# Context blocks 3+1 over two slots, and a new order of prologue, attention start and statistics in a macaron layer

### What does this kernel compute?

```python
x = x + 0.5 * ffn(layernorm(x))      # f = 0 in the kernel
x = x + mha(layernorm(x))            # 16 heads of width 8
x = x + 0.5 * ffn(layernorm(x))      # f = 1, the same weights
```

```python
v   = sum_e gate_v[e] * (x @ v_w[h, e])            # per head h
ctx = softmax(q @ k.T / sqrt(128)) @ v             # 512 x 512 scores
out = sum_h sum_e gate_o[e] * (ctx @ o_w[h, e])
```

### What was edited?

1. Context blocks 0, 1 and 2 go into slot k = 1 and block 3 into k = 2, in both feed-forward phases.
2. Prologue, DVE: the low part of `mh` goes behind the gates; the reciprocal for the output gates is cut in four, one behind each of slots -3 to 0; plus one signals `one_added`. POOL: the first weight split comes behind the bias rows and `one_added`, the second behind `gates_in`; the split of `wqs`, `wks` goes to slot 72. The first query product goes from slot -3 to -1. 22 idle products in place of 36.
3. The low part of the second half of the value weights (heads 2 to 7) goes from DVE to POOL, slot k = 3.
4. In slots 125 to 134 of f = 0 the attention steps come ahead of the slot's outputs and context, on every engine.
5. Statistics for f = 1 begin at step 156 (160), its transposes at 172 (170), logits at 178 (176), ranking at 200 (198).

```diff
+FIRST_QUERY = (-1, -V_AHEAD)
-IDLE_PRODUCTS = 36
-CONTEXT_BLOCKS = ((), (0, 1), (2, 3), ())
+IDLE_PRODUCTS = 22
+CONTEXT_BLOCKS = ((), (0, 1, 2), (3,), ())
-AGAIN, TURN_AGAIN, LOGITS_AGAIN, RANK_AGAIN = 160, 170, 176, 198
+AGAIN, TURN_AGAIN, LOGITS_AGAIN, RANK_AGAIN = 156, 172, 178, 200
...
         s += STEPS_BESIDE.get(at, 0)
+        if at in STEPS_BESIDE:
+            order.append((3, at))
...
-                    if t == -V_AHEAD:
+                    if t == FIRST_QUERY[f]:
                         query(0)
...
-                    if 0 <= t - O_BEHIND < TILES:
-                        outputs(t - O_BEHIND, 0)
-                        outputs(t - O_BEHIND, 1)
-                    for c in CONTEXT_BLOCKS[k] if 1 <= g <= HEADS else ():
-                        context(g - 1, c)
+                    if not (f == 0 and t in STEPS_BESIDE):
+                        ending(t)
...
+                    if f == 0 and t <= 0:
+                        own.link(v.reciprocal(left[:, t + V_AHEAD, 0:HE], xn[:, t + V_AHEAD, HE:]))
...
-                    if f == 0 and k >= 2 and 0 <= g < H - 2:
-                        split_values(g + 2, k - 2)
+                    if f == 0 and k == 2 and 0 <= g < H - 2:
+                        split_values(g + 2, 0)
...
-            split_values(0)
             pool.wait_ge(small_in, SMALL)
...
-            split_values(1)
-            pool.wait_ge(mha_hi, 1)
-            for w, whole in ((wqs, wqf), (wks, wkf)):
-                g_.tensor_tensor(w[:, 1, :], whole[:], w[:, 0, :].bitcast(F32), ALU.subtract)
+            pool.wait_ge(one_added, 1)
+            split_values(0)
...
             pick_first(0, best_masked, best_picked)
+            pool.wait_ge(gates_in, 1)
+            split_values(1)
...
+                    if f == 0 and k == 3 and 0 <= g < H - 2:
+                        split_second(g + 2)
```

More of the change, by code:

```diff
@@ L749, in keep_clock, with ending @@
                         mm(cb[:], xhl[0][:, 0, 0:P], wv[:, 0, 0, 0:G, :], start=True, stop=True)
+                def ending(t):
+                    g, k = t // QT, t % QT
+                    if 0 <= t - O_BEHIND < TILES:
+                        outputs(t - O_BEHIND, 0)
+                        outputs(t - O_BEHIND, 1)
+                    for c in CONTEXT_BLOCKS[k] if 1 <= g <= HEADS else ():
+                        context(g - 1, c)
                 def slot(t):
-                    if t == -V_AHEAD:
+                    if t == FIRST_QUERY[f]:
                         query(0)
@@ L1060, in outputs, with ending @@
                     last.then_inc(o_act, 1)
+                def ending(t):
+                    g, k = t // QT, t % QT
+                    if 0 <= t - O_BEHIND < TILES:
+                        outputs(t - O_BEHIND)
+                    if k == 2 and 1 <= g <= HEADS:
+                        context(g - 1)
                 def slot(t):
-                    if t == -V_AHEAD:
+                    if t == FIRST_QUERY[f]:
                         query(0)
@@ L1095, in slot @@
                         split_values(g + 2, halves[k - 1])
[L1096 to L1101, removed]
+                    if not (f == 0 and t in STEPS_BESIDE):
+                        ending(t)
+                return slot, ending
             def mha():
@@ L1309, in _ @@
             dve.wait_ge(lg_exp, 1)
-            own.link(v.tensor_scalar_add(pr, pr, 1.0))
+            v.tensor_scalar_add(pr, pr, 1.0).then_inc(one_added, 1)
+            dve.wait_ge(one_added, 1)
             own.link(v.reciprocal(xn[:, :, 0:HE], xn[:, :, 0:HE]))
+            for s in range(PICKS):
+                first_pick(0, s, best_masked)
+            dve.wait_ge(setup_copied, 1)
+            v.tensor_copy(rsb[:, 0:H], tb[:, 3 * P:3 * P + 1].to_broadcast([P, H]))
+            own.link(v.tensor_scalar_mul(rsb[:, H:2 * H], tb[:, 3 * P:3 * P + 1].to_broadcast([P, H]), 0.5))
+            v.tensor_copy(tick[:], tick[:]).then_inc(route_copied, 1)
+            first_weights(0, best_picked, gates_in)
             for h in range(2):
@@ L1316, in _ @@
                     .then_inc(mh_lo, 1)
[L1317 to L1321, removed]
-            own.link(v.tensor_scalar_mul(rsb[:, H:2 * H], tb[:, 3 * P:3 * P + 1].to_broadcast([P, H]), 0.5))
-            v.tensor_copy(tick[:], tick[:]).then_inc(route_copied, 1)
-            first_weights(0, best_picked, gates_in)
             dve.wait_ge(x_rest, 16)
@@ L1465, in slot @@
                         prepare_early(QT * h + k)
-                    if 0 <= t - O_BEHIND < TILES:
-                        outputs(t - O_BEHIND)
-                    if k == 2 and 1 <= g <= HEADS:
-                        context(g - 1)
+                    if not (f == 0 and t in STEPS_BESIDE):
+                        ending(t)
+                    if f == 0 and t <= 0:
+                        own.link(v.reciprocal(left[:, t + V_AHEAD, 0:HE], xn[:, t + V_AHEAD, HE:]))
                     if f == 0 and 0 <= t < len(FIRST_PICKS):
@@ L1617, in clear_attention @@
             def clear_attention():
+                pool.wait_ge(mha_hi, 1)
+                for w, whole in ((wqs, wqf), (wks, wkf)):
+                    g_.tensor_tensor(w[:, 1, :], whole[:], w[:, 0, :].bitcast(F32), ALU.subtract)
                 pool.wait_ge(setup_copied, 1)
```

36 lines of the change are left out of this document (23 added, 13 removed).

### What did one profiled run look like?

One profiled execution on the slowest core, in us unless ns is written; L12 is line 12 of the kernel. 1 busy time (PEld: TensorE's weight loads), 2 busy tenths in 40 slices (PEclk: granted clock), 3 DMA queues, 4 the chain that ended last, 5 costly groups with the idle time before them and its releaser, 6 DMA issues.

```text
span 1528.8 us, 25886 instructions
## 1 busy us (share of the span) xinstructions
PE 1469.9 (96%) x7263; PEld 1104.6 (72%) x7263; DVE 1277.4 (84%) x3381; ACT 1206.7 (79%) x3603; POOL 988.5 (65%) x1752
## 2 busy tenths in 40 slices
PE   7899999999999999979989999999999999999997
PEld 5677888888888788743333358887888788888885
DVE  6999889988988877788878848988898889888875
ACT  4788888888888888738887888888888788888885
POOL 4588877777777677652351236777677767776665
PEclk9999999999999999999999999999999999999999
DMA  6234533322243225302211013333233333333321
GB/s 201 85 126 149 193 138 111 111 110 104 105 141 108 102 105 207 116 23 71 93 59 56 15 69 125 111 111 110 96 109 109 110 116 111 111 111 117 111 83 35
DMA packets 50837, 163.48 MB, mean 107 GB/s; under 512 B 3460, under 2 KB 26630, under 8 KB 34310
## 3 DMA queue, kind: packets, MB, share of 16 engines
q1 hardware_dynamic: 50694, 161.82, 30.2%
HBM read 136.64 MB, written 25.17 MB: 106 GB/s over the span
## 4 chain that ended last, share of the span: by engine, by line
PE 47%; DVE 6%; ACT 2%; issue 1%; POOL 1%; POOLq 0%; ACTq 0%; DVEq 0%
PE bank L535 10%; PE bank L536 10%; PE bank L537 10%; PE bank L702 3%; PE bank L850 3%; DVE mmax L1489 3%; PE bank L815 3%; PE bank L717 2%; PE bank L715 2%; PE bank L716 2%; DVE ot L1379 1%; PE bank L835 1%; ACT ot L1058 0%; PE bank L860 0%; PE bank L824 0%
## 5 line engine op out<-in xcount | busy, mean ns | idle before, releaser
L1019 ACT ACTIVATE vt<-bank,gate 128x128 f32<-128x128 f32 x1024 | 293.1, 374 | 104.0 <-PE bank L537 89.9
L1379 DVE SCALAR_TENSOR_TENSOR ot<-bank,gn,ot 128x128 f32<-128x128 f32 x1024 | 287.8, 343 | 70.8 <-ACT ot L1058 52.6
L1644 POOL TENSOR_TENSOR vt<-vt 128x256 f32<-128x256 f32 x256 | 197.2, 770 | 220.1 <-DVE vt L1365 219.1
L1058 ACT ACTIVATE ot<-bank,gn 128x128 f32<-128x128 f32 x1024 | 291.9, 372 | 24.7 <-PE bank L537 17.3
L1365 DVE SCALAR_TENSOR_TENSOR vt<-bank,gate,vt 128x128 f32<-128x128 f32 x1024 | 285.8, 341 | 11.6 <-ACT vt L1019 9.4
L1670 POOL TENSOR_TENSOR ot<-ot 128x256 f32<-128x256 f32 x252 | 194.7, 773 | 88.0 <-DVE ot L1379 84.2
L1392 DVE TENSOR_TENSOR pt<-bank,pt 128x512 fp32r<-128x512 f32 x256 | 175.5, 685 | 69.7 <-ACT pt L1046 69.3
L535 PE MATMUL bank<-wv,xhl 128*128 128x512 f32 x512 | 224.1, 438 | 3.0 <-DVE vt L1365 2.1
L535 PE MATMUL bank<-wo,chl 128*128 128x512 f32 x512 | 206.1, 403 | 6.2 <-DVE chl L1348 4.9
L1035 ACT ACTIVATE pp<-bank,nmin 128x512 f32<-128x512 f32 x256 | 178.2, 696 | 42.5 <-DVE nmin L1355 40.6
L1355 DVE TENSOR_REDUCE nmin<-bank 128x1 f32<-128x512 f32 x256 | 173.4, 677 | 37.1 <-PE bank L537 33.7
(11 more groups left out here) (195 smaller groups left out, 2998.5 us busy)
## 6 DMA issues: line engine op xcount, KB each, us to landing
wv<-wv_split SPq DMA_DIRECT2D x56, 1024.0 KB, 4.8
wo<-wo_split SPq DMA_DIRECT2D x56, 1024.0 KB, 4.8
wv_split<-wv SPq DMA_DIRECT2D x8, 1024.0 KB, 5.1
wo_split<-wo SPq DMA_DIRECT2D x8, 1024.0 KB, 7.1
qk<-qk_rows SPq DMA_DIRECT2D x32, 256.0 KB, 2.8
qk_rows<-qs SPq DMA_DIRECT2D x24, 256.0 KB, 2.9
rawv<-in_L_ffn_v_w SPq DMA_DIRECT2D x8, 512.0 KB, 6.2
rawo<-in_L_ffn_o_w SPq DMA_DIRECT2D x8, 512.0 KB, 8.2
```

The costliest lines, as they stand in the source:

```text
L1019: last = activation(vt[:, u % 2, e * P:(e + 1) * P], gb[0][:, e * P:(e + 1) * P], ACT.Copy, scale=gate[:, n % 2, k, h * E + e:h * E + e + 1])
L1058: last = activation(ot[:, u % 2, e * D:(e + 1) * D], output_bank(f, i, 0)[:, e * D:(e + 1) * D], ACT.Copy, scale=gn[:, j % 2, k, e:e + 1])
L1379: last = v.scalar_tensor_tensor(o, output_bank(f, i, 1)[:, e * D:(e + 1) * D], gn[:, j % 2, k, G + e:G + e + 1], o, ALU.mult, ALU.add)
L1644: own.link(g_.tensor_tensor(a[:, 0:2 * P], a[:, 0:2 * P], a[:, 2 * P:4 * P], ALU.add))
```

### What were the times without the change?

| | |
|---|---|
| median of 3 runs | 1533.58 us (1531.26 to 1534.4) |
| the profiled execution's own time | 1530.61 us |
| its span, first to last instruction | 1528.8 us |
| PE busy | 1469.9 us (96%) |
| DVE busy | 1277.4 us (84%) |
| ACT busy | 1206.7 us (79%) |
| POOL busy | 988.5 us (65%) |
| mean granted TensorE clock | 0.990 |

### Did it help?

Faster: a run takes 1.1% less time than it did.

| | before | changed |
|---|---|---|
| median of the runs | 1533.58 us | 1515.88 us |
| lowest to highest, 3 runs each | 1531.26 to 1534.40 | 1512.78 to 1516.08 |
| profiled execution, its span | 1530.61, 1528.8 us | 1512.78, 1511.0 us |
| mean granted clock of the span | 0.990 | 0.998 |

The ratio is 0.9886, with a 95% interval of 0.987 to 0.9902: 17.7 us faster, where 16.4 were forecast and the forecast of 1517.2 us is 1.3 us too high.

A forecast was written before the change was run, and what follows sets the result against it. PE, busy 1469.9 of 1528.8 us, was taken as the bound, with gains only where it stands still or is starved. Terms 3.7 + 1.7 + 0.3 - 0.25 + 4.5 + 6.5 = 16.4 us took 1533.58 to 1517.2 us; range 1510.5 to 1526.

The forecast's parts named there:

- Prologue, 3.7: Kernel start: gates 4.7 us earlier, less 0.5 and 0.5 for moved work; 3.7 us gained, bounds 2 and 5.
- Weight splits, 1.7: Early heads: six splits leave DVE for 2.2 us, less 0.5 for slowed ranking; 1.7 us gained, bounds 0 and 3.4.
- 0.1 each or so: Early heads: POOL's six splits slow DVE's ranking operations beside them by this much each; 0.5 us deducted in all.
- Context blocks, 0, 0.3 and -0.25: Context copies: 0 in 50 full heads, 0.3 us gained in the first, 0.25 lost in the last head of f = 1.
- Slots 125 to 134, 4.5: Feed-forward's end: row maxima ahead of `ot` cover DVE's waits; 4.5 us gained, from a loss of 1 to a gain of 8.
- rival (b): Slots 125 to 134: PE waits for row maxima before its outputs, losing what DVE gains; term 0, 1521.7 us, chance 0.17.
- Statistics, 6.5: Statistics for f = 1: the wait for POOL's normalisation goes; 6.5 us gained, bounds 2 and 9.6.
- rival (a): Statistics: the wait moves on to logits and next output transposes, clock drops again; term 2, 1521.7 us, chance 0.17.
- Joints together: The two places where phases meet: slots 125 to 134, forecast at 4.5 us gained, and the statistics, at 6.5.

The follow-up runs named there:

- tail: Changed kernel with outputs and context of slots 125 to 134 ahead of the attention's steps again; 1522.62 us, ratio 0.9923.
- the doubled scores: Changed kernel with the scores of the attention's steps 0 to 31 computed twice, 32 more products on PE; 1520.61 us, ratio 0.9916.
- early alone: Changed kernel with statistics for f = 1 begun at 156, but transposes, logits and ranking at the old 170, 176, 198; 1520.78 us, ratio 0.9913.

### Why was the prediction right, and where it was off?

- **Sum.** 16.4 us forecast, 17.7 measured. The parts are less exact than the sum, and that is luck: splits and context blocks came out some 1 us worse each, slots 125 to 134 some 2 us better, and full heads of f = 1 gave 1 us that was not forecast.
- **Prologue, 3.7.** 3.8 to 3.95 at head 0, and about 0.5 given back in heads 0 to 7 by the moved work. The gates came 4.3 us earlier in one profile and 4.6 in the other, for 4.7: POOL's split held the comparison 0.5 and 0 for 0.3, and POOL's `xn` the sum over `tops` 0.37. What was not seen is that the old order also pays for a late `mh`, 1 us.
- **Weight splits, 1.7.** The step that failed is the deduction of "0.1 each or so" for POOL's splits beside DVE, taken from ranking operations. The split is long (1.29 us) and may meet any DVE operation: 0.96 us in head 1 alone, where it met the normalisation. Counting the early splits in full was right for heads 2 and 3 (1.8 us) and wrong for head 1. Measured 0.6 to 0.9 in the heads. Over the whole way from head 0 to head 7 the change has gained nothing against before, the splits' gain being used up by the work that the prologue moved there.
- **Context blocks, 0, 0.3 and -0.25.** 0 in full heads is right, 476 products. The 0.3 of the first heads wasn't there. The last head lost 0.28 at `chl` as said, but head 62 lost as much by the same wait, and the outputs behind lost another 0.3: 0.9 in all. The step counted one head where there are two in which PE waits for the copy.
- **Slots 125 to 134, 4.5.** 6.7 to 7.7 between the profiles and 5.9 to 6.7 by undoing it. The mechanism is the one named. DVE's share of time came out at 0.87 (45.27 of 52), as assumed; the size is off because the term took 52 us of a way that lasts 59.57 from head 31 to step 40: by the shares, 0.785 before and 0.871 after, it comes to 59.57 x 0.785 / 0.871 = 53.7, or 5.9 us. The rest, 1.8 and 0.8 us, goes along with the clock, 1.00 over the stretch in the first profile and 0.93 in the second; no experiment parts the two. Against rival (b): PE waits for `mmax`, 1.83 us at most. That no wait ahead of `ot` would exceed 0.5 us was wrong, two of 0.93 and 0.92 are left.
- **Statistics, 6.5.** 6.4 between steps 152 and 184, 5.8 to 6.6 by undoing. No wait moved on to the logits; rival (a) did not come.
- **Joints together.** Added, the two terms are 11.0; undone together they cost 10.2, undone singly 11.7. At the two places themselves nothing is shared in the profiles; the difference is one half clock in head 32.
- **Left open.** Full heads of f = 1 last 19.12 us in the change and in every kernel made from it, with blocks, splits, tail or statistics undone, and 19.17 before: from head 34 to head 62 that makes 1.0 us (540.96 for 539.99 and 540.05), which no experiment placed. And how much the clock and how much the waits contribute: the median clocks are 0.989 before (47 runs) and 0.995 in the change, and at about 1 us for each 0.001 (last section) some 6 of the 17.7 us would be clock, an estimate. If the clock stays up because PE waits less, it is part of what the change does; the doubled scores did not show that, so this cause stays open too.

### What carries over to other kernels?

Read a stretch where two phases meet for who waits for whom in the order of the queue, and put the operation that waits longest behind those that are ready: that was worth 6 us in ten slots. Before choosing which end of a late chain to move, try each end alone: here two steps later did nearly all that four steps earlier and two later did together, and four steps earlier alone most of it in the profile. And compare medians and clocks, not one profile with another: the first profile of this change showed 3 us more than its usual run.

### What did the runs show of the hardware?

**POOL's work holds some of DVE's operations until it ends.** In four profiles DVE's comparison started beside POOL's split, at different distances from its end, and ended 0.28 to 0.29 us behind the split's end every time: it took 2.16, 2.42, 0.93 and, with the splits on DVE, 0.70 us, and 0.43 far from any split:

```profile
13.58 2.35 POOL L1599 TENSOR_TENSOR wv<-rawv,wv 128x1024 fp32r<-128x1024 f32 x1
...
15.52 0.70 DVE L1237 TENSOR_TENSOR picked<-xn,tops 128x256 bf16<-128x256 f32 x1
```

In the same stretches the reciprocal (1.75 us), the row maxima `tops` (0.42) and the `mh` operations, which read a PSUM bank and one tile, took no longer than without POOL. The Trainium skill (SBUF — State Buffer, section "Who interferes with whom") calls the port pair that both share an exclusive lock; it says that a VectorE instruction with two SBUF inputs contends with a GpSimd instruction that reads SBUF, and one with at most one SBUF input outside the two-port modes does not. The traces agree with both halves, and with its list that has `tensor_scalar` among those that can contend: the plus one took 0.80 us and not 0.43, DVE's `xn` 1.72 and not 0.76.

**The clock is not a property of the program alone.** The same instructions gave mean clocks of 0.998 and 0.995, and once 0.983. In 13 of the 14 profiles some half clock lies between 640 and 710 us, where slots 125 to 134 and the steps behind them are, with PE waits of 0.3 to 2.4 us, but not at the same places in two executions, and adding 32 products there did not keep it away. Each 0.001 of mean clock, some 3 us of half clock, went with about 1 us of time (the change: 1512.78 at 0.998, 1515.88 at 0.995, 1528.90 at 0.983; early alone: 1518.22 at 0.993, 1527.26 at 0.986). By place: 3.4 us of half clock made head 32 longer by 1.5 us, and 20.5 us of it (statistics undone, 690 to 710 us) the way from step 40 to step 152 by 7.6 us (92.69 for 85.05).
